# Reordering the seam between feed-forward and graph attention: copies ahead of the gates, second affinities and keys ahead of the last turn back

## What was changed

Four orders are changed, and no instruction is added or removed. On TensorE the second affinities of pair 0 and the keys of pair 1 go in front of the last turn back, around the turn of pair 2. On ScalarE the copy of the turned rows of pair 1 goes in front of the gate of pair 14, and the copy of its turned self features in front of the gate of pair 15. On VectorE the bias of the second affinities of pair 0 is added in front of the residual of pair 15 instead of at the head of the graph's first body.

```diff
         begin.wait_keys(1)
         turn_back(pair(PAIRS - 2))
         begin.turn_self(pair(1))
+        begin.affinity(pair(0), 1)
         begin.turn_x(pair(2))
+        begin.keys(pair(1))
         turn_back(pair(PAIRS - 1))
-        begin.affinity(pair(0), 1)
-        begin.keys(pair(1))
         begin.queries(pair(1))
         pe.wait_ge(x2_ready, PAIRS)
...
         begin.copy_keys(pair(0))
+        begin.save_xT(pair(1))
         gate(pair(PAIRS - 2))
-        begin.save_xT(pair(1))
         load_table(act, ACT.Exp, tables_loaded)
+        begin.save_selfT(pair(1))
         gate(pair(PAIRS - 1))
-        begin.save_selfT(pair(1))
         begin.weights(pair(0), 0)
         begin.save_xT(pair(2))
...
         test_rows(pair(PAIRS - 2))
+        begin.add_bias(pair(0), 1)
         residual(pair(PAIRS - 1))
...
+            if here and not at(s, 0):
+                add_bias(s, 1)
             if here:
-                add_bias(s, 1)
                 row_max(s, 1)
```

## The program it belongs to

```python
mod = silu(c) @ W_mod + b_mod            # shift, scale and gate, twice
x = x + g_msa * attention(modulate(layernorm(x), sh_msa, sc_msa))
x = x + g_mlp * (gelu(modulate(layernorm(x), sh_mlp, sc_mlp) @ W1 + b1) @ W2 + b2)

# graph: v = x, q = condition, adj = mask (32, 128, 128, 11)
q_exp = where(v.sum(-1) == 0, 0, q)
self_feat = concat([v, q_exp]) @ W_self.T + b_self
for d in range(2):                        # adjacency, and adjacency turned
    kv = self_feat[:, :20]
    qh, kh = self_feat @ Wq[d].T + bq[d], kv @ Wk[d].T + bk[d]      # 16 heads of 8
    aff = qh . kh / sqrt(8), masked, + label_bias
    w = softmax(aff)                      # over 20 nodes
    output += (w @ kv) @ Wout[d].T + bout[d]
return v + relu(output)
```

## The kernel as it stood

| what | value |
|---|---|
| time, median of 3 runs | 641.67 us (641.25 to 642.58) |
| time of the profiled execution | 642.22 us |
| its span | 640.7 us |
| TensorE busy, whole span | 623.2 us (97%) |
| VectorE, ScalarE, GpSimd busy | 509.4, 478.8, 290.7 us |
| TensorE busy in 480 to 485 us | 5.00 of 5.00 us |
| TensorE busy in 485 to 490 us | 3.53 of 5.00 us |
| TensorE busy in 490 to 495 us | 4.64 of 5.00 us |
| TensorE busy in 495 to 500 us | 5.00 of 5.00 us |
| second affinities of pair 0 (L1903) | start 490.36, 0.81 us |
| keys of pair 1 (L1869) | start 491.10, 0.64 us |
| bias added to the second affinities (L2101) | start 491.55, 0.89 us |
| two residuals of pairs 14 and 15 (L1514) | start 488.67 and 490.56, 0.42 us each |
| key blocks of pair 1 on GpSimd (L1791) | start 492.40, 1.69 us |

### Profiler output for the unedited kernel

The page is one execution under the profiler, slowest core; times in us unless marked ns, Lnnn a source line. Parts: engine busy times, 40 slices in busy tenths (PEclk is TensorE's granted clock), DMA queues, the critical chain, the costliest instruction groups (busy, mean ns, idle before and its releaser), DMA issues.

```text
span 640.7 us, 17312 instructions
## 1 busy us (share of the span) xinstructions
PE 623.2 (97%) x5572; PEld 539.3 (84%) x5572; DVE 509.4 (80%) x1117; ACT 478.8 (75%) x1721; POOL 290.7 (45%) x354
## 2 busy tenths in 40 slices
PE   8899999999999999999999999889998999999996
PEld 7788888888888888888888888779987888888885
DVE  6889887878778788878787886978866888888876
ACT  4897887877878879778779788758786656565652
POOL 4444353444452543544434525446554345544551
PEclk9999999999999999999999999999999999999998
DMA  7301011011010110110101102023342121222101
GB/s 238 83 22 46 10 48 47 14 45 36 24 45 8 52 46 8 45 44 17 45 25 36 45 1 62 18 60 106 115 125 66 50 69 45 54 65 65 41 26 34
DMA packets 54675, 32.50 MB, mean 51 GB/s; under 512 B 15201, under 2 KB 52465, under 8 KB 54641
## 3 DMA queue, kind: packets, MB, share of 16 engines
q1 hardware_dynamic: 53008, 27.85, 16.0%
q0 software_dynamic: 1632, 4.21, 2.0%
HBM read 25.74 MB, written 6.31 MB: 50 GB/s over the span
## 4 chain that ended last, share of the span: by engine, by line
PE 90%; DVE 8%; ACT 1%; issue 1%; POOL 0%; DVEq 0%; ACTq 0%; POOLq 0%
PE banks L626 10%; PE banks L652 9%; PE banks L637 8%; PE banks L1931 7%; PE banks L597 6%; PE banks L601 4%; PE banks L598 4%; PE banks L1344 4%; PE banks L1903 3%; PE banks L610 3%; PE banks L1917 3%; PE banks L1891 2%; PE banks L672 2%; PE banks L673 2%; PE banks L612 2%; PE banks L611 2%
## 5 line engine op out<-in xcount | busy, mean ns | idle before, releaser
L543 POOL TENSOR_TENSOR late_blocks<-late_blocks,p_rsum 128x512 f32<-128x512 f32 x128 | 130.5, 1040 | 214.3 <-DVE p_rsum L968 214.3
L840 ACT ACTIVATE late_blocks<-banks,neg_max 128x128 f32<-128x128 f32 x512 | 182.2, 390 | 0.8 <-DVE neg_max L961 0.8
L840 ACT ACTIVATION_READ_ACCUMULATOR late_blocks<-banks,neg_max 128x1 f32 x512 | 118.8, 232 | 0.0
L818 ACT ACTIVATE wide<-banks 128x512 f32<-128x512 f32 x126 | 77.4, 614 | 40.4 <-PE banks L601 35.4
L981 DVE CAST oT_hi<-banks 128x512 fp32r<-128x512 f32 x60 | 41.5, 691 | 62.3 <-PE banks L652 62.3
L597 PE MATMUL banks<-xT_hi,w_qkv_hi 128*128 128x256 f32 x256 | 82.4, 322 | 0.2
L961 DVE TENSOR_REDUCE neg_max<-banks 128x8 f32<-128x1024 f32 x64 | 77.2, 1206 | 2.7 <-PE banks L626 1.6
L626 PE MATMUL banks<-wide 64*128 64x128 f32 x1024 | 74.4, 285 | 0.0
L601 PE MATMUL banks<-xT_hi,w_qkv_lo 128*128 128x256 f32 x256 | 71.7, 280 | 0.3 <-DVE w_qkv_lo L215 0.3
L598 PE MATMUL banks<-xT_lo,w_qkv_hi 128*128 128x256 f32 x256 | 71.6, 280 | 0.0
L626 PEld LDWEIGHTS banks<-wide 64*128 64x128 f32 x1024 | 62.1, 187 | 10.7 <-issue 7.9
(11 more groups left out here) (172 smaller groups left out, 1558.5 us busy)
## 6 DMA issues: line engine op xcount, KB each, us to landing
early<-in_mask SPq DMA_DIRECT2D x16, 220.0 KB
early<-in_mask SPq DMA_DIRECT2D x80, 44.0 KB
x_in<-in_x SPq DMA_DIRECT2D x16, 128.0 KB, 2.2
x_res<-in_x SPq DMA_DIRECT2D x16, 128.0 KB, 2.3
x_scratch<-x SPq DMA_DIRECT2D x16, 128.0 KB, 1.9
f_x_in<-x_scratch SPq DMA_DIRECT2D x16, 128.0 KB, 2.4
f_x_res<-x_scratch POOLq DMA_DIRECT2D x16, 128.0 KB, 2.8
x_scratch<-f_x POOLq DMA_DIRECT2D x16, 128.0 KB, 2.2
```

The source lines that it names most:

```text
L543: pool.tensor_tensor(p[:, par, heads, :], p[:, par, heads, :], p_rsum[:, par, heads].unsqueeze(2).broadcast_to([128, 4, T]), ALU.mult).the ...
L818: act.activation(dst, proj_ps[k % 2], ACT.Copy).then_inc(proj_saved[k % 2], 1)
L840: act.activation(p[:, par, m, :], s_ps[par][:, e, j, :], ACT.Exp, bias=neg_max[:, par, 4 * e + j:4 * e + j + 1], accum_out=p_sum[:, par, m ...
```

## Forecast, written ahead of the run

The prediction took TensorE, busy 97% of the span, to bound the kernel where the change acts. The queries' earlier start gave the sum 641.67 - 0.92 = 640.75 us, predicted as 640.8 us, range 639.9 to 641.9.

## On the chip

Change in run time: -0.17%.

The changed kernel takes 640.75 us (640.39 to 641.67, 20 runs) against 641.77 us (641.25 to 642.93, 20 runs): a ratio of 0.9983, 95% interval 0.9977 to 0.9989, about 1.0 us faster. The profiled execution took 640.49 us (642.22 us before) and its span is 639.0 us (640.7).

A forecast was written before the change was run, and what follows sets the result against it.

The forecast's parts named there:

- TensorE bounds the seam, and what is won there stays won: Between feed-forward and graph: TensorE, busy 97% of the span, can win only its idle time there, together 1.83 us.
- ScalarE is the new limit: Before the queries: they wait for ScalarE's copy of pair 2's turned rows, leaving about 0.5 us of TensorE idle time.
- The copy's end hardly moves: ScalarE's copy for pair 2 ends near 490.6 instead of 490.63; queries start near 490.65 instead of 491.57, 0.92 us won.
- The bias add moved ahead of the last residual is off TensorE's path: On VectorE: bias add (0.89 us) ends near 490.65, residual 0.1 us later, row maximum earlier; no effect on TensorE's path.
- The way to the slower side: Pair 1's affinities wait for GpSimd's key blocks (1.69 us), about 642.3 us; chance 0.10 of over 0.2% slower.

## Review

### Why the prediction came out right, and which of its steps did not hold

The change made the kernel 1.0 us faster (641.77 to 640.75 us, ratio 0.9983, 0.9977 to 0.9989); 0.92 us was forecast, with 640.8 us. The main cause is that TensorE idles less at the seam between feed-forward and graph: the second affinities of pair 0 and the keys of pair 1 fill its wait, and ScalarE's copies, made earlier, shorten it. "Seam" stands here for the stretch from TensorE's first affinities of pair 0 to its turn of the rows of pair 3, 13.28 us before and 12.38 us after. In TensorE's timeline the stretch from the first affinities of pair 0 to those of pair 1 shrinks from 10.10 to 8.98 us, 1.12 us, of which 0.22 us is lost right behind it, so 0.90 us of the 1.0 us is seen there. With GpSimd's order as it is, this gain holds only because VectorE's bias add was moved too, which the prediction gave no worth.

- **TensorE bounds the seam, and what is won there stays won.** Held. Its largest summed matmul wait after 500 us is 0.6 us before and after, and from the turn of pair 3 to that of the last pair TensorE takes 109.27 us before and after. The time fell by 1.02 us where the seam shows 0.90 us; the 0.12 us between them are less than executions of one kernel differ by.

- **Either order alone gives a part, both together the rest.** The prediction took them together, and gave no share to each. In the stretch between the two affinities, TensorE's order alone wins 0.86 us, ScalarE's alone 0.46 us, both 1.12 us: in part they remove the same idle time. As times, ScalarE's order alone gave 641.04 us against 641.8 us, ratio 0.9987 (0.9977 to 0.9997), and TensorE's alone a loss, told below.

- **ScalarE is the new limit: the queries wait for its copy of the turned rows of pair 2.** Held. TensorE idled 0.43 us before the queries, where about 0.5 was forecast. With GpSimd's key blocks held back, and that copy put ahead of the Exp as well, this idle time vanished, the seam went from 12.16 to 11.64 us, and the kernel took 640.35 us, ratio to the kernel before 0.9974 (0.9964 to 0.9983), against 640.66 us without the move of the copy, 0.9983 (0.9974 to 0.9993). The trace shows the step; the times alone do not.

- **The copy's end hardly moves, so the queries win 0.92 us.** Mis-sized. They won 1.14 us, since the copy ended 0.25 us earlier. Gate, Exp and copy were added up with their whole durations (which from 488.75 give 490.68, written as 490.6), but they overlap: the gate starts at 488.06 and takes 0.80 us, yet the Exp starts 0.69 us later, and the copy 0.63 us after the start of the Exp, which takes 0.74 us. On the time scale of the kernel before, which is 0.61 us later, the copy ended at 490.38.

- **The bias add moved ahead of the last residual is off TensorE's path; the residual comes 0.1 us later and the row maximum earlier.** Wrong, the step that failed. Counted from the first affinities of pair 0, the residual came 0.30 us earlier (5.62 instead of 5.92 us) and the row maximum 0.91 us later (8.75 instead of 7.84 us). With both orders in and only the bias add put back the kernel took 642.05 us against 641.8 us, ratio 1.0002 (0.9993 to 1.0012): no gain that can be told from none. TensorE then waits 0.95 us, ahead of multiplying the weights by the values, for the values that VectorE masks, against 0.15 us with the bias moved. The reason is a collision that the new TensorE order makes: the keys of pair 1 are now saved before the last store is issued, so GpSimd starts its key blocks 0.02 us behind it, and VectorE's last test of the rows for zeros, 0.17 us before, takes 2.31 us, until the key blocks end. With TensorE's order alone the kernel is slower, 643.08 us against 641.8 us, ratio 1.0035 (1.0015 to 1.0056); the test takes 2.30 us, TensorE waits 1.53 us, and the seam shows 0.73 us of the loss. With both orders and the key blocks held until the test is done, the test takes 0.17 us, and even with the bias put back the kernel takes 640.72 us against 641.95 us, ratio 0.998 (0.997 to 0.9989).

- **The way to the slower side: the affinities of pair 1 wait for GpSimd's key blocks, made behind the last store.** It was named at the right place, with the wrong victim. TensorE's affinities of pair 1 never waited for them; VectorE did, and its loss of 2.1 us reached TensorE only as 0.15 to 1.53 us, depending on what stood behind the test.

So the size came out right in part by two errors that cancel: 0.22 us more was won before the queries, and 0.22 us was lost to the collision (with the key blocks held until the second row maximum the seam is 12.16 us instead of 12.38). That they cancel is luck. Had the change lacked its VectorE part, the same reasoning would have forecast the same 0.92 us, and been wrong: that kernel took 642.05 us.

### What to carry to other kernels

When work moves earlier on the engine that bounds the kernel, look at what it makes ready on the other engines, and list the pairs of instructions that will then run at the same time and did not before. A move that looks idle, such as an add taken out of a queue on a slack engine, can be what keeps another move's gain; run the parts one by one before crediting them. Where the operations of an engine overlap in the trace, as ScalarE's do here, sum a chain by the distances of their starts and not by their durations.

### What the runs showed of the hardware

A tiny operation of VectorE was held for over 2 us by operations of GpSimd. In the three kernels where the keys of pair 1 were saved before the last store was issued, and nothing else held the key blocks back, VectorE's last test of the rows, on 128x2 elements, took 2.30 or 2.31 us. It ended 0.04 to 0.06 us behind the second of GpSimd's two key blocks, which follow each other at once and take 1.69 us together (492.87 against 491.12 + 1.69 = 492.81 us in the changed kernel; 493.98 against 493.94 with TensorE's order alone; 493.15 against 493.11 with the bias put back). In the other five, the kernel before among them, it took 0.17 us, though GpSimd began to issue the same store 0.18 or 0.19 us before it. In three of these five the keys were saved just as early, but GpSimd had to wait for VectorE, for this test or for the row maximum behind it, before it could start the key blocks. So it is the key blocks that hold the test, and not the store.

The Trainium skill, page "SBUF — State Buffer", section "Who interferes with whom", says that a tensor_scalar of VectorE can use both of its port pairs when its operands meet certain conditions, that one of these pairs is shared with GpSimd, and that whichever of the two issues later waits for the whole instruction of the other. The trace agrees that one waits for the other to end, here for two instructions in a row; which ports the test used no run shows. On the order it does not agree by the recorded starts: the test starts at 490.56 us and the key blocks at 491.12 us, 0.56 us later, and a test of 0.17 us would have been over by then. Whether the recorded starts are the moments at which the two issue, no run here shows. What decided in these kernels was whether the key blocks were free to run behind the store. Why the test is held from that early on stays open, and so does whether a form of the test that uses other ports would escape.
